# Two of the five row additions of two image tiles moved from VectorE to GpSimd, in a vision-tower kernel on eight cores

## The chip, the cores and the metric

The kernel runs on all 8 cores of one Trainium2 chip. Each core gets 16 of the 128 images and the same weights; no core talks to another. The metric is the time in microseconds on the device of the slowest core. The engines are named as the profile names them: PE is TensorE (PEld its weight loads), DVE is VectorE, ACT is ScalarE, POOL is GpSimd, SP is SyncE, which here only issues transfers.

## What is computed

Cut to what matters here, for images of 64x64 pixels with 128 channels:

```python
y = depthwise_conv3x3(x, conv_w) + conv_b                 # x: 128 images, 64 x 64 x 128, f32
h = mean over windows of 8 x 8 pixels of y                # 64 tokens an image
h = concat(cls_tok, h)                                    # 65 tokens
h = h + mix(layernorm(h))      # projection to 4 streams, 3 stages: causal FFT convolution, product with a stream
xn = layernorm(layernorm(h))
o[e] = gelu(xn @ W1[e] + b1[e]) @ W2[e] + b2[e]           # 8 experts, hidden 512
h = h + layernorm(xn' + sum of the top 2 experts, weighted)
```

Convolution and window mean are both linear, so the kernel never forms the convolved image. It sums the pixels of each window, keeps the sums that differ at the window's edges apart, multiplies them with coefficients made from the nine taps, and lets nine small matrix products add the neighbours' edges.

## The kernel before

**Tiles and groups.** A tile `t` is 128 windows (two images), a row `r` of it one of the eight pixel rows of each window: 128 partitions x 1024 f32 (512 KB). A core has 8 tiles. They are worked on in 5 groups of 1, 2, 2, 2 and 1 tiles (`GROUP_TILES`), so tile 0 is group 0, tiles 1 and 2 are group 1, tiles 3 and 4 group 2.

**A tile on DVE.** "rows": five additions of whole rows (`PLAN_ALL`, `add_rows`, L1187), each 128x1024: number 0 adds row 3 onto row 1, number 1 row 4 onto row 2, number 2 row 5 onto row 1, number 3 row 6 onto row 2, and number 4 row 2 onto row 1. Tiles 4, 5 and 6 have three of the additions done by accumulating transfers which POOL issues (L694, "issue_sum"), and two on DVE. Then "cols" (L1205, 4 instructions), "whole" (L1216, 4) and "terms" (L1230 and L1233). After "terms" the tile's convolution can run on PE, nine products (`convolve`, stage "conv", matmul form spread_sb,terms).

**A group.** After its last conv a group goes through "pooled" (ACT, by_ch), "pool_T" (L864) and "proj" (wc,by_ch) on PE, "h0", "stats0" (DVE, L1091 to L1102), "std0" (POOL, a power -0.5 at L630) and "xp" (ACT). Then three mixing stages of "dft" (PE, xp,dft_sb), "products" (DVE, L1296 and L1304), "idft" (PE, prod,idft_sb) and "y" (DVE, L1309), "h1" (DVE), "std1" (POOL, L630 and L634), "xhat" (ACT), "xhat_T" (PE, L902), "xn" (ACT, xn_hi and xn_f), "xn_lo" (DVE, L1322), "gate" (PE, wg,xn_f), "top2" and "confs" (DVE), and the experts: "ffn1" (PE), "gelu" (ACT, hid), "ffn2" (PE, w2s,hid), "scale" (ACT), "add" (POOL, L707). In group 0 ffn1 is xn_f,w_stage, in two halves to an expert; POOL also makes a low part of each expert's weights ("split_lo", L687, 128x512) and a product for the class token ("cls_hid", L683), and PE has "cls_ffn2" (w2s,cls_hid), one block to an expert, which the token's path alone needs. While group 0 has nothing for PE, "warm" products (wc,ident_sb) fill it.

**Ring.** Rows lie in `xb`, a ring of 20 places. SP issues the loads in a fixed order (tile 0, constants, tiles 1 and 2, expert weights, tiles 3 to 7), and before a load it waits until the place's last user is through: for rows 0, 1 and 7 that tile's "terms", for the others the addition that read them.

**Order.** Each engine runs its instructions in a fixed order. `order_of_stages` makes it ahead of time: it plays all stages of `stage_graph` with a cost in ns written beside each, and always takes next the stage that could start first (with `urgency`, `SHIFT` and `PATIENCE` as ties and allowances). So a changed cost or engine of one stage can change the order of all engines everywhere after it. Waits are on semaphores that count finished instructions; `added(t, n)` is the count that addition n of tile t brings.

## Time and profile before

| | us |
|---|---|
| median of 3 runs | 262.03 (261.97 to 262.37) |
| the profiled execution, its own time | 261.06 |
| its span, slowest core (core 1) | 259.0 |
| spans of the 8 cores | 253.6 to 259.0 |
| PE busy | 215.0 (83%) |
| DVE busy | 165.3 (64%) |
| POOL busy | 98.5 (38%) |

The span runs from the first to the last instruction of the core; the execution's own time has 2.1 us more around it. The shares are averages over stretches with different limits, so they say little about one place. All rows below are of core 1.

### The profile page before, as it was taken

Reading aid. Unit: us, or ns where it says so; the run is one execution under the profiler, and the core shown is the slowest. Engines: PE = TensorE matmul, PEld = TensorE weight load, DVE = VectorE, ACT = ScalarE, POOL = GpSimd, SP = SyncE. Lnnn points to the kernel's source line nnn. Section 1 sums busy time; section 2 is a strip of 40 time slices with the busy share of each in tenths; the row PEclk is TensorE's granted clock in tenths of the full one; section 3 lists DMA queues with packets and bytes.
Section 4 is the critical chain, followed back from the end, with each engine's and each line's share of the span. In section 5 each row is a group of like instructions: output and inputs, shape, how many; then the busy total and the mean of one; then the engine's idle time right before and its main releaser. Section 6 shows DMA issues by size and latency. Waiting matters only on the chain.

```text
span 259.0 us, 4701 instructions; the slowest of 8 cores (253.6 to 259.0 us)
## 1 busy us (share of the span) xinstructions
PE 215.0 (83%) x1659; PEld 196.1 (76%) x1659; DVE 165.3 (64%) x473; ACT 111.9 (43%) x309; POOL 98.5 (38%) x131
## 2 busy tenths in 40 slices
PE   0039949999689999299999896999999999999960
PEld 0015948899588877199979895879999999989850
DVE  0035998999995878788996999898650534231000
ACT  0005405003884600451544154664249856568740
POOL 0000783015699538910512037611112452124433
PEclk9999999999999999869999997999999999999996
DMA  3999997999999998999999900210000000000000
GB/s 74 221 283 263 361 327 240 314 269 316 216 339 350 326 330 202 176 187 261 285 269 271 235 13 0 94 20 3 0 4 0 1 12 11 3 0 0 17 7 10
DMA packets 15927, 40.87 MB, mean 158 GB/s; under 512 B 3072, under 2 KB 5152, under 8 KB 15904
## 3 DMA queue, kind: packets, MB, share of 16 engines
q1 hardware_dynamic: 11600, 33.14, 41.7%
q0 software_dynamic: 1296, 4.72, 10.0%
q10 hardware_dynamic: 3008, 2.71, 4.5%
q8 instruction: 13, 0.21, 0.3%
q14 instruction: 10, 0.08, 0.1%
HBM read 40.03 MB, written 0.53 MB: 157 GB/s over the span
## 4 chain that ended last, share of the span: by engine, by line
PE 44%; DVE 22%; DMA 15%; issue 6%; POOL 4%; ACT 4%; ACTq 4%; POOLq 0%; DVEq 0%
PE bank L721 43%; DMA xb<-in_x 15%; DVE xb L1187 6%; DVE xb L1205 4%; DVE xb L1216 2%; ACT hid L926 2%; ACTq L955 2%; POOL rstd L630 1%; DVE prod L1296 1%; DVE terms L1233 1%; ACTq L574 1%; POOL xb L694 1%; DVE terms L1230 1%; DVE bn L1091 1%; DVE prod L1304 1%
## 5 line engine op out<-in xcount | busy, mean ns | idle before, releaser
L926 ACT ACTIVATE hid<-bank,b1s 128x256 f32<-128x256 f32 (+2 forms) x160 | 57.5, 435 | 47.7 <-PE bank L721 45.3
L721 PE MATMUL bank<-w2s,hid 128*128 128x128 f32 x512 | 64.7, 275 | 1.0 <-ACT scaled L926 1.0
L721 PEld LDWEIGHTS bank<-w2s,hid 128*128 128x128 f32 x512 | 60.8, 192 | 1.2 <-ACT hid L926 1.2
L707 POOL TENSOR_TENSOR acc<-acc,scaled 128x256 f32<-128x256 f32 (+1 forms) x40 | 28.9, 724 | 67.1 <-ACT scaled L926 66.0
L1187 DVE TENSOR_TENSOR xb<-xb 128x1024 f32<-128x1024 f32 x31 | 39.7, 1290 | 6.0 <-DMA xb<-in_x 5.7
L721 PE MATMUL bank<-xn_hi,w_hi 128*128 128x256 f32 x96 | 32.1, 334 | 0.9 <-ACT hid L926 0.4
L1205 DVE TENSOR_TENSOR xb<-xb 128x384 f32<-128x384 f32 (+2 forms) x32 | 29.2, 911 | 0.7
L721 PE MATMUL bank<-xn_lo,w_hi 128*128 128x256 f32 x96 | 27.6, 288 | 0.0
L721 PE MATMUL bank<-xn_hi,w_lo 128*128 128x256 f32 x96 | 27.6, 288 | 0.0
L721 PE MATMUL bank<-wc,ident_sb 128*128 128x128 f32 x220 | 26.9, 276 | 0.0
L721 PEld LDWEIGHTS bank<-wc,ident_sb 128*128 128x128 f32 x220 | 25.7, 192 | 0.7 <-issue 0.7
L721 PE MATMUL bank<-spread_sb,terms 128*128 128x128 f32 (+2 forms) x144 | 21.1, 305 | 5.3 <-DVE terms L1233 5.2
L721 PEld LDWEIGHTS bank<-spread_sb,terms 128*128 128x128 f32 x144 | 19.5, 206 | 6.6 <-DVE terms L1233 6.1
L926 ACT ACTIVATE scaled<-bank,conf 128x128 f32<-128x128 f32 x64 | 21.1, 379 | 7.2 <-PE bank L721 6.8
L721 PEld LDWEIGHTS bank<-xn_hi,w_hi 128*128 128x128 f32 x96 | 19.1, 199 | 3.2 <-ACT hid L926 1.6
L630 POOL TENSOR_TENSOR rstd<-rstd,neg_half 128x2 f32<-128x2 f32 (+2 forms) x10 | 10.2, 1024 | 28.4 <-DVE shift L1102 28.3
L721 PE MATMUL bank<-hid 128*128 128x384 f32 (+1 forms) x10 | 6.4, 818 | 17.2 <-DMA ln_bc<-in_ln_b 17.2
L721 PE MATMUL bank<-xn_f,w_stage 128*128 128x129 f32 (+1 forms) x128 | 17.9, 280 | 2.9 <-ACT hid L926 2.9
L721 PEld LDWEIGHTS bank<-xn_lo,w_hi 128*128 128x128 f32 x96 | 19.1, 199 | 0.7 <-issue 0.7
L721 PEld LDWEIGHTS bank<-xn_f,w_stage 128*128 128x128 f32 x128 | 15.9, 192 | 4.2 <-issue 3.0
L721 PEld LDWEIGHTS bank<-xn_hi,w_lo 128*128 128x128 f32 x96 | 18.9, 197 | 0.0
L721 PEld LDWEIGHTS bank<-hid 128*128 128x128 f32 x10 | 3.1, 317 | 20.0 <-DMA ln_bc<-in_ln_b 17.2
(131 smaller groups left out, 330.6 us busy)
## 6 DMA issues: line engine op xcount, KB each, us to landing
xb<-in_x SPq DMA_DIRECT2D x39, 512.0 KB, 12.6
xb<-in_x SPq DMA_DIRECT2D x24, 256.0 KB, 14.9
xb<-in_x POOLq DMA_DIRECT2D x9, 512.0 KB, 8.5
xb<-in_x ACTq DMA_DIRECT2D x8, 256.0 KB, 16.0
w_stage<-in_w SPq DMA_DIRECT2D x8, 256.0 KB, 14.6
w2s<-in_w SPq DMA_DIRECT2D x8, 256.0 KB, 14.7
spread_sb<-in_whole SPq DMA_DIRECT2D x1, 576.0 KB, 3.3
out_dram<-ot ACTq DMA_DIRECT2D x6, 64.0 KB, 2.1
```

The source lines that it names most:

```text
L574: eng.dma_start(xb[p0:p0 + blocks * HALF, n, :], windows[first:first + blocks, r, half * HALF:(half + 1) * HALF])\
L630: eng.tensor_tensor(rstd[:, 0:n, 0:nt], rstd[:, 0:n, 0:nt], neg_half[:, 0:n, 0:nt], ALU.pow)\
L694: eng.dma_start(xb[:, place(g, dst), :], windows[first:first + BLOCKS, src, half * HALF:(half + 1) * HALF], accum_op=ALU.add).then_inc(x_s ...
L707: eng.tensor_tensor(acc[:, g % 2, 0:nt], acc[:, g % 2, 0:nt], scaled[:, k % 2, 0:nt, :], ALU.add)\
L721: return nc.tensor.matmul(o, lhsT, rhs, start=start, stop=stop)
L926: return nc.scalar.activation(o, i, f, **kw)
L955: eng.dma_start(dst, src).then_inc(S["consts_loaded"], 16)
L1091: last = V.bn_stats(bn6[:, t, :], src[:, t, :])
L1187: V.tensor_tensor(d, d, a, ALU.add).then_inc(S["rows_added"], 1)
L1205: V.tensor_tensor(d, d, a, ALU.add).then_inc(S["cols_added"], 1)
L1216: V.tensor_tensor(d, d, a, ALU.add).then_inc(S["whole_added"], 1)
L1230: V.tensor_tensor(out4[:, :, 0:2, :], rows[:, :, 0:2, :], coef4[:, :, 0:2, :], ALU.mult)\
```

## The change

In tiles 1 and 2 the additions number 1 and 3 (rows 4 and 6 onto row 2) are done by POOL instead of DVE. They count on a semaphore of their own, and `stage_graph` gives them a cost of 2400 ns on POOL in place of 1225 ns on DVE. Addition 4 still runs on DVE and waits for POOL's number 3.

```diff
+POOL_TILES = (1, 2)
+POOL_ROWS = (1, 3)
...
+def on_pool(t, n):
+    return t in POOL_TILES and n in POOL_ROWS
...
-                put("DVE", 1225, w, "rows", t, n, after + [("rows", t, b) for b in earlier])
+                on_pool = t in POOL_TILES
+                after += [("pool_rows" if on_pool and b in POOL_ROWS else "rows", t, b) for b in earlier]
+                if on_pool and n in POOL_ROWS:
+                    put("POOL", 2400, w, "pool_rows", t, n, after)
+                else:
+                    put("DVE", 1225, w, "rows", t, n, after)
...
+                if stage == "pool_rows":
+                    (dst, src), earlier = row_plan(g)[k]
+                    for before in earlier:
+                        eng.wait_ge(S["pool_rows_added"], added(g, before))
+                    for r in (src,) if earlier else (dst, src):
+                        eng.wait_ge(x_row[place(g, r)], XROW * landings(g, r))
+                    d, a = xb[:, place(g, dst), :], xb[:, place(g, src), :]
+                    eng.tensor_tensor(d, d, a, ALU.add).then_inc(S["pool_rows_added"], 1)
...
                 for before in earlier:
-                    eng.wait_ge(S["rows_added"], added(t, before))
+                    eng.wait_ge(S[rows_name(t, before) + "_added"], added(t, before))
```

The orders change with it. On POOL, in the part before group 0's experts (L630 and L649 are the power, L634 and L653 the product behind it, L687 and L706 split_lo), before:

```order
22 L630 TENSOR_TENSOR cls_rstd<-cls_rstd,neg_half 128x2
23 L634 TENSOR_TENSOR cls_shift<-cls_rstd,cls_shift 128x2
24 L630 TENSOR_TENSOR rstd<-rstd,neg_half 128x1
25 L630 TENSOR_TENSOR rstd<-rstd,neg_half 128x2
26 L634 TENSOR_TENSOR shift<-rstd,shift 128x2
27 L687 TENSOR_TENSOR w_lo<-w_stage,w_hi 128x512 x3
```

and of the change (L715 is the new addition):

```order
22 L649 TENSOR_TENSOR cls_rstd<-cls_rstd,neg_half 128x2
23 L653 TENSOR_TENSOR cls_shift<-cls_rstd,cls_shift 128x2
24 L715 TENSOR_TENSOR xb<-xb 128x1024
25 L649 TENSOR_TENSOR rstd<-rstd,neg_half 128x1
26 L715 TENSOR_TENSOR xb<-xb 128x1024 x3
27 L649 TENSOR_TENSOR rstd<-rstd,neg_half 128x2
28 L653 TENSOR_TENSOR shift<-rstd,shift 128x2
29 L706 TENSOR_TENSOR w_lo<-w_stage,w_hi 128x512 x2
```

All four additions stand ahead of group 0's std1 (row 27), with std0 (row 25) between the first and the other three.

On PE, around the convolution of tile 2 (spread_sb,terms; xn_f,w_stage is ffn1 of group 0, w2s,hid its ffn2), before:

```order
48 L721 MATMUL bank<-xn_f,w_stage 128x129 x4
49 L721 MATMUL bank<-w2s,hid 128x128 x4
50 L721 MATMUL bank<-xn_f,w_stage 128x129 x4
51 L721 MATMUL bank<-w2s,hid 128x128 x4
52 L721 MATMUL bank<-xn_f,w_stage 128x129 x4
53 L721 MATMUL bank<-w2s,hid 128x128 x4
54 L721 MATMUL bank<-xn_f,w_stage 128x129 x2
55 L721 MATMUL bank<-spread_sb,terms 128x32x4
```

and of the change:

```order
47 L748 MATMUL bank<-b2s,confT 128x128
48 L748 MATMUL bank<-xn_f,w_stage 128x129 x4
49 L748 MATMUL bank<-w2s,hid 128x128 x4
50 L748 MATMUL bank<-xn_f,w_stage 128x129 x2
51 L748 MATMUL bank<-spread_sb,terms 128x32x4
```

Four halves of ffn1 (x2 each) and two ffn2 blocks that stood ahead of tile 2's convolution now stand behind it.

On PE, where group 2 comes to its experts (L902 and L929 are xhat_T, spread_sb,terms is the convolution of tile 6, wg,xn_f the gate), before:

```order
244 L721 MATMUL bank<-w2s,hid 128x128 x16
245 L902 MATMUL bank<-ident_sb,xhat 128x128 x2
246 L721 MATMUL bank<-spread_sb,terms 128x32x4
247 L721 MATMUL bank<-spread_sb,terms 128x32x5
248 L721 MATMUL bank<-spread_sb,terms 128x32x4 x2
249 L721 MATMUL bank<-spread_sb,terms 128x32x5
250 L721 MATMUL bank<-spread_sb,terms 128x32x4
251 L721 MATMUL bank<-spread_sb,terms 128x32x5
252 L721 MATMUL bank<-spread_sb,terms 128x32x4 x2
253 L721 MATMUL bank<-wg,xn_f 128x8 x2
254 L721 MATMUL bank<-xn_hi,w_hi 128x256
```

and of the change:

```order
242 L748 MATMUL bank<-w2s,hid 128x128 x8
243 L748 MATMUL bank<-spread_sb,terms 128x32x4
244 L748 MATMUL bank<-spread_sb,terms 128x32x5
245 L748 MATMUL bank<-spread_sb,terms 128x32x4 x2
246 L748 MATMUL bank<-spread_sb,terms 128x32x5
247 L748 MATMUL bank<-spread_sb,terms 128x32x4
248 L748 MATMUL bank<-spread_sb,terms 128x32x5
249 L748 MATMUL bank<-spread_sb,terms 128x32x4 x2
250 L929 MATMUL bank<-ident_sb,xhat 128x128 x2
251 L748 MATMUL bank<-wg,xn_f 128x8 x2
252 L891 MATMUL bank<-ident_sb,by_ch 128x128 x2
253 L748 MATMUL bank<-xn_hi,w_hi 128x256
```

The transpose of group 2 has gone from ahead of tile 6's convolution to behind it.

## Rows read from the trace of the kernel before

**Rows 1.** Windows of core 1: window, length, busy (x instructions), PE clock, DMA share, GB/s

```profile
38.00:60.00 22.00, 21.54 (x179) 20.38 (x180) 20.81 (x68) 3.91 (x9) 3.73 (x6) 1.00 0.89 277
60.00:78.00 18.00, 14.52 (x122) 13.85 (x121) 17.46 (x31) 12.80 (x37) 14.56 (x13) 1.00 0.98 285
78.00:104.00 26.00, 25.53 (x196) 20.62 (x196) 19.48 (x57) 8.04 (x22) 17.17 (x22) 1.00 0.96 300
104.00:111.00 7.00, 2.04 (x10) 1.60 (x9) 5.48 (x20) 2.67 (x6) 6.65 (x10) 0.79 1.00 176
165.00:259.00 94.00, 83.23 (x689) 79.11 (x688) 37.79 (x149) 54.11 (x161) 30.16 (x48) 0.98 0.04 9
```

**Rows 2.** Timeline of PE: start, length, engine, line, form, [idle before <- releaser]

```profile
77.94 2.42 PE L721 MATMUL bank<-spread_sb,terms 128*128 128x128 f32 x18 [1.16 <-DVE terms L1233]
...
107.67 0.44 PE L902 MATMUL bank<-ident_sb,xhat 128*128 128x128 f32 x2 [3.56 <-ACT xhat L926]
...
110.53 0.58 PE L721 MATMUL bank<-xn_hi,w_hi 128*128 128x256 f32 x1 [0.28 <-DVE xn_lo L1322]
```

**Rows 3.** Timeline of DVE, 41 to 60

```profile
41.28 1.22 DVE L1187 TENSOR_TENSOR xb<-xb 128x1024 f32<-128x1024 f32 x1
42.42 0.29 DVE L1091 BATCH_NORM_STATS2 bn<-h 128x6 f32<-128x128 f32 x1
44.21 1.22 DVE L1187 TENSOR_TENSOR xb<-xb 128x1024 f32<-128x1024 f32 x1
46.10 0.42 DVE L1296 TENSOR_TENSOR prod<-bank,filt_re 128x256 f32<-128x256 f32 x1
50.96 1.35 DVE L1205 TENSOR_TENSOR xb<-xb 128x1152 f32<-128x1152 f32 x1
59.13 0.55 DVE L1233 TENSOR_TENSOR terms<-xb,coef_all 128x384 f32<-128x384 f32 x1
```

**Rows 4.** Timeline of POOL and DVE, where both work at once

```profile
61.45 1.63 POOL L687 TENSOR_TENSOR w_lo<-w_stage,w_hi 128x512 fp32r<-128x512 f32 x1 [3.13 <-ACT w_hi L926]
61.87 2.30 DVE L1187 TENSOR_TENSOR xb<-xb 128x1024 f32<-128x1024 f32 x1
82.60 1.27 POOL L687 TENSOR_TENSOR w_lo<-w_stage,w_hi 128x512 fp32r<-128x512 f32 x1
82.73 1.16 DVE L1099 TENSOR_SCALAR rstd<-mv 128x2 f32<-128x2 f32 x1
```

**Rows 5.** Timeline of POOL, one addition of 128x256 by itself

```profile
136.75 0.73 POOL L707 TENSOR_TENSOR acc<-acc,scaled 128x256 f32<-128x256 f32 x1 [3.36 <-ACT scaled L926]
```

**Rows 6.** Line L574, loads of xb issued 39.9 to 40.5, then 41.0 to 41.9

```profile
L574 SPq DMA_DIRECT2D xb<-in_x x1: 1032/1032/1032, 39.9 to 39.9; - x1
...
DMA to landing us min/median/max: 8.8/8.8/8.8
...
L574 SPq DMA_DIRECT2D xb<-in_x x2: 692/693/694, 41.0 to 41.7; - x2
...
DMA to landing us min/median/max: 9.6/9.9/10.2
```

**Rows 7.** Timeline of PE, blocks of group 0

```profile
71.70 1.06 PE L721 MATMUL bank<-w2s,hid 128*128 128x128 f32 x8
72.59 1.06 PE L721 MATMUL bank<-xn_f,w_stage 128*128 128x129 f32 x8
...
101.33 2.78 PE L721 MATMUL bank<-w2s,cls_hid 128*1 128x128 f32 x24
```

**Rows 8.** Timeline of PE, ACT and DVE, 157 to 162

```profile
157.79 0.44 PE L902 MATMUL bank<-ident_sb,xhat 128*128 128x128 f32 x2 [1.48 <-ACT xhat L926]
158.94 4.07 PE L721 MATMUL bank<-spread_sb,terms 128*128 128x128 f32 x18 [0.71 <-DVE terms L1233]
158.73 0.56 ACT L926 ACTIVATE xn_f<-bank,ln_bc,ln_gc 128x256 f32<-128x256 f32 x1
160.88 0.42 DVE L1322 TENSOR_TENSOR xn_lo<-xn_f,xn_hi 128x256 fp32r<-128x256 f32 x1
```

## What the change will do to the time

> **What bounds the kernel now.** I read the windows by stage first. DVE is busy 20.81 of 22 us from 38 to 60 and 17.46 of 18 us from 60 to 78 [rows 1]: there it works through tiles 1 and 2, and PE waits 1.16 us for tile 2's terms before its convolution at 77.94 [rows 2]. From 78 to 104 PE itself is full, 25.53 of 26 us [rows 1]: mixing of group 1, the rest of group 0's experts and the class token's blocks, in one fixed order. Then PE has a real hole, 3.56 us before the transpose at 107.67 among others, and group 1's experts start at 110.53 [rows 2]. Behind that PE is the busiest engine to the end, 83.23 of the last 94 us [rows 1], with its matmuls one after another and gaps of a fraction of a microsecond at the activations of the last group. So the time is about (start of group 1's experts) + (PE's work behind it), and the start hangs on DVE up to tile 2's terms and on PE from there. A shift of the start by 1 us is worth about 1 us at the end, and the later loads shift with it, because SP waits for the terms of the tiles before.
>
> **What one addition costs on either engine.** On DVE a row addition is recorded with 1.22 us, and the next instruction begins 1.14 us after it did (41.28 to 42.42) [rows 3], so one addition less is worth 1.14. On POOL the trace has none of 128x1024. Alone, 128x256 took 0.73 us [rows 5] and 128x512 took 1.27 us [rows 4]: 0.54 us for 256 elements more, so 1.27 + 2 x 0.54 = 2.35 us for 1024. I take that; the bounds are 1.27 (the shorter row itself) and 2.54 (twice it).
>
> Do the two run side by side? At 61.45 POOL's 128x512 starts and takes 1.63 us, ending at 63.08; DVE's addition beside it takes 2.30 us, and 2.30 - 1.22 = 1.08 us is about the time that POOL needed. At 82.60 POOL has a 1.27 us instruction, to 83.87, and a DVE instruction of two elements a partition, begun at 82.73, ends at 83.89 after 1.16 us [rows 4]. So the one that comes second stands until the first is through; a small one too. This is the mechanism by which I judge the change: it takes 4 x 1.14 = 4.6 us off DVE and puts 4 x 2.35 = 9.4 us on a path where DVE is shut out, save for DVE instructions that read PSUM and so have one input in SBUF (products, y) and for DVE's idle time, of which there is almost none.
>
> The Trainium skill says the same, and more sharply (SBUF — State Buffer, "SBUF: two separate sides"): VectorE with two SBUF inputs and GpSimd reading SBUF use one shared port pair under an exclusive lock, held for a whole instruction, and the loser blocks. The trace agrees with that in the two pairs just named. Read as "nothing of the 9.4 us hides", the sum up to tile 2's terms would be +4.8 us; the sum by rows below has +1.8.
>
> **Step A, DVE until tile 1's terms.** POOL's first addition stands behind the class token's statistics, as DVE's at 41.28 did [rows 3].
> - Tile 1, number 1: POOL about 41 to 43.3. In the old order DVE had its own addition there. The statistics of group 0, begun at 42.42 before [rows 3], are held by POOL and end some 0.5 us late, at 43.7.
> - Tile 1, number 3: POOL has group 0's short power first, then this one, 44.4 to 46.8. DVE's next addition, at 44.21 before [rows 3], now starts at 46.8: +2.6.
> - Tile 2, number 1 needs row 4, the fourth load, issued at 39.9, landed 8.8 us later, 48.7 [rows 6]. POOL 48.7 to 51.1. DVE's products, at 46.10 before [rows 3] and so 48.7 now, read PSUM and take two times 0.42 us to 49.5; what follows them waits to 51.1: +1.6, so +4.2. Tile 1's number 3 is no longer here: -1.14, so +3.0.
> - Tile 2, number 3 needs row 6, issued at 41.7 and landed 10.2 later, 51.9 [rows 6]. POOL 52.7 to 55.1, behind tile 1's addition 4. The columns, at 50.96 before [rows 3], start at 55.1: +4.1.
>
> From there to the end of tile 1's terms nothing is new: 59.13 + 0.55 [rows 3] + 4.1 = 63.8. **A = +4.1 us.** Bounds: if POOL and DVE did not touch each other, -2.3; if nothing hid, 9.4 - 2.3 = +7.1.
>
> **Step B, tile 2.** DVE had 18.2 us from there to 77.9 [rows 2], with POOL's weight splits between, which remain. Two additions go: -2.3. Tile 2's terms end at 77.9 + 4.1 - 2.3 = 79.7: **A + B = +1.8 us**. B is bounded by -2.3 and, because group 0's gate is now behind tile 1's convolution and DVE may have to wait for its bias, 0.
>
> **Step C, PE behind tile 2's convolution.** Four halves of ffn1 and two ffn2 blocks have moved behind it. Two rows give a block: ffn2 begins at 71.70 and the next, one expert's ffn1, at 72.59, so 0.89 us [rows 7]; four halves and two ffn2 blocks are 4 x 0.89 = 3.6 us. Three instead of five of the class token's blocks stand ahead of the last idft: three of them took 2.78 us [rows 7], 0.93 each, so -1.9. As PE is full from 78 to 104, this lies on the path: **C = +1.7 us**. Group 1's experts would start at 110.53 + 1.8 + 1.7 = 114.0. The two blocks of the class token moved behind it only fill the hole at 107.67. Bounds: 0 (if group 1's waits for DVE and ACT take it up) and +3.6.
>
> **Step D, group 2.** Before, the transpose ran at 157.79, then tile 6's convolution from 158.94 for 4.07 us, and under it ACT and DVE made xn [rows 8]. Now the transpose stands behind the convolution. What was under it is bared: transpose to end of xn_f is 159.29 - 157.79 = 1.5 us, and DVE's low part follows, 0.42 us [rows 8], and the gate about as long again with the hand-over between: 2.5 together. Against that, tile 6's terms come some 0.6 us earlier, because one of its columns additions has moved ahead of the statistics. The convolution took 4.07 us here against 2.42 us for tile 2's [rows 2, 8], so up to 1.65 us may come back if the hole before it is shorter. I take a bit more than half of 2.5. **D = +1.5 us**, between 0 and +2.5.
>
> **Sum.** 4.1 - 2.3 + 1.7 + 1.5 = +5.0 us. The profiled execution took 261.06 us, so 266.1; the median of the runs is 0.97 us above it, so 262.03 + 5.0 = **267.0 us**.
>
> The expert weights' splits, group 0's additions on POOL and the accumulating transfers come 2 to 5 us later; they are not on the path as long as group 1's std1 finds POOL free. The loads are covered by a DMA that is 0.89 to 1.00 busy up to 111 [rows 1] and are queued ten microseconds deep [rows 6], so tile 3's later start costs nothing by itself.
>
> **Rivals.**
> 1. *The additions on POOL are hidden and DVE wins.* For it: POOL was busy only 3.73 of 22 us from 38 to 60 [rows 1]. It needs the two pairs of [rows 4] to be chance. Then A = -2.3 and B = -2.3, C and D stay: -4.6 + 1.7 + 1.5 = -1.4, or -3 if D goes: 260.6 to 259. It decides as soon as less than half of the 9.4 us is felt by DVE. Against it: both pairs fit to 0.1 us. Chance 0.12.
> 2. *The delay is taken up behind tile 2.* Terms late by 1.8, but PE's waits among the mixing stages and the hole of 3.56 us take up C and D's slack is larger than I think: within 0.5 us of before, 262. Chance 0.08.
> 3. *PE's hole moves and the clock falls with it.* Convolution 2 stands earlier in PE's order and waits longer. Around the hole of 3.56 us the granted clock was 0.79 over 104 to 111, where it is 1.00 from 78 to 104 [rows 1, 2]: part of that stretch ran at the lower of the two levels, 1.2 in place of 2.4 GHz. If that comes in the full stretch from 78 to 104, some 3 us are added, and if the output's scaling on POOL now stands just ahead of group 1's std1, 1 to 2 us more: 270 to 272. Chance 0.15.
> 4. My forecast, 264 to 269.5: chance 0.65.
>
> **How the numbers follow.** The likeliest is 267.0. The range reaches from 260.8 (rival 1 half true) to 271: it leaves out about 0.1 below and 0.08 above. Likeliest case's own range: 264 to 269.5. A measurement of this kernel tells about 0.2% (0.5 us) from no change. Faster by more than that: rival 1 and a little of rival 2, 0.14. Within: 0.06. Slower: 0.80.
>
> **What the profile after would show.** POOL's four additions at 2.3 to 2.5 us where POOL goes first and up to 1.2 us more where it waits for DVE, and beside them DVE instructions stretched by the same amount, the small ones above all (A). Tile 1's terms ending near 63.8 instead of 59.7, tile 2's near 79.7. On PE, an idle piece ahead of tile 2's convolution and all of group 0's moved blocks between it and the last idft (C). Group 1's experts starting near 114. At group 2 the convolution of tile 6 ahead of the transpose and a hole behind it (D). I am wrong if DVE's instructions next to POOL's additions keep their lengths, if tile 2's terms end before 77.9, or if PE shows idle time in the 78 to 104 stretch that swallows the moved blocks.

## The result: the change is slower, 271.8 us

| | median | range | ratio to before, 95% |
|---|---|---|---|
| before, same chip | 262.20 | 261.97 to 262.46 | |
| the change | 271.82 | 270.15 to 272.61 | 1.0362 [1.0318, 1.0407] |

The change costs 9.6 us where +5.0 was predicted, and 271.8 lies just above the range's end of 271.0. The direction was right, the size was not. Some executions are slow (one die at a lower clock and over 1% longer, or a time over 1.5% above the kernel's fastest): all ratios are of the fast ones alone, the medians in us take in the slow ones (one of the change's four, three of e13's six), and the profiles of e3, e5 and e8 are of slow ones.

To see where it went I cut each core's span at four marks that can be read in every trace: T0, T1 and T2 are the ends of the "terms" of tiles 0, 1 and 2 on DVE, X1 and X2 the starts of the first expert product (xn_hi,w_hi) of groups 1 and 2 on PE. Each number is the median over the 8 cores of the profiled execution, so a row does not add up exactly to its span.

| us | T0 | T0 to T1 | T1 to T2 | T2 to X1 | X1 to X2 | X2 to end | span |
|---|---|---|---|---|---|---|---|
| before | 36.2 | 23.0 | 18.2 | 32.5 | 49.5 | 96.4 | 256.6 |
| the change | 36.4 | 29.3 | 14.3 | 34.4 | 53.9 | 96.7 | 265.6 |
| difference | +0.2 | +6.3 | -3.9 | +1.9 | +4.4 | +0.3 | +9.0 |
| predicted | | A +4.1 | B -2.3 | C +1.7 | D +1.5 | 0 | +5.0 |

A and B together are +2.4 for the +1.8 predicted, C is +1.9 for +1.7. **By these medians D is the step that failed: +4.4 for +1.5.** Before, the eight cores lie between 49.2 and 49.9 us in that stretch, except core 1 with 52.7; all rows ahead of the prediction are core 1's. On core 1 alone the steps read differently: A +8.6, B -3.9, C +1.5, D +1.3, and X2 to the end +1.7. The last section comes back to that.

### The profile page after: what moved, and what is told of

It reads as the page before. It is cut to its first block, busy times and chain, and to the rows that moved or that the text cites. A ratio compares the mean times of both kernels' runs of the same rounds, so it can differ in the third digit from the quotient of the medians.

```text
span 269.4 us, 4701 instructions; the slowest of 8 cores (261.5 to 269.4 us)
## 1 busy us (share of the span) xinstructions
PE 218.8 (81%) x1659; PEld 200.5 (74%) x1659; DVE 166.5 (62%) x469; ACT 110.9 (41%) x309; POOL 102.5 (38%) x135
## 4 chain that ended last, share of the span: by engine, by line
PE 53%; DVE 16%; issue 7%; ACT 7%; DMA 6%; POOL 6%; ACTq 4%; POOLq 0%; DVEq 0%
PE bank L748 53%; DMA xb<-in_x 6%; DVE xb L1214 3%; ACTq L982 3%; ACT hid L953 3%; DVE xb L1232 2%; POOL rstd L649 1%; DVE prod L1331 1%; ACTq L593 1%; DVE xb L1243 1%; DVE cls_acc L1133 1%; DVE prod L1323 1%; POOL acc L734 1%; POOL ot L662 1%; DVE terms L1260 1%
## 5 line engine op out<-in xcount | busy, mean ns | idle before, releaser
L748 PE MATMUL bank<-w2s,hid 128*128 128x128 f32 x512 | 66.8, 281 | 1.0 <-ACT scaled L953 1.0
L748 PEld LDWEIGHTS bank<-w2s,hid 128*128 128x128 f32 x512 | 62.4, 196 | 2.4 <-ACT hid L953 1.2
L1214 DVE TENSOR_TENSOR xb<-xb 128x1024 f32<-128x1024 f32 x27 | 33.7, 1259 | 3.2 <-DMA xb<-in_x 2.9
L748 PE MATMUL bank<-xn_hi,w_hi 128*128 128x256 f32 x96 | 31.1, 324 | 1.3 <-ACT hid L953 1.2
L748 PE MATMUL bank<-wc,ident_sb 128*128 128x128 f32 x220 | 28.5, 286 | 0.0
L748 PEld LDWEIGHTS bank<-wc,ident_sb 128*128 128x128 f32 x220 | 27.2, 201 | 0.5 <-issue 0.5
L748 PE MATMUL bank<-xn_f,w_stage 128*128 128x129 f32 (+1 forms) x128 | 19.3, 293 | 3.0 <-ACT hid L953 3.0
L748 PEld LDWEIGHTS bank<-xn_f,w_stage 128*128 128x128 f32 x128 | 17.3, 205 | 4.2 <-issue 3.2
L1323 DVE TENSOR_TENSOR prod<-bank,filt_re 128x256 f32<-128x256 f32 x24 | 10.1, 421 | 11.6 <-PE bank L748 11.6
```

Source lines behind the costliest of these rows:

```text
L748: return nc.tensor.matmul(o, lhsT, rhs, start=start, stop=stop)
L1214: V.tensor_tensor(d, d, a, ALU.add).then_inc(S["rows_added"], 1)
L1323: V.tensor_tensor(prod[:, 2 * m:2 * m + 2, t], CHAIN[t][:, 0:2 * CH].rearrange("p (z c) -> p z c", z=2), f[:, k, :].unsqueeze(1).to_broadc ...
```

## The profile after

The windows of core 1, cut at the same stages, whose rows of before are [rows 1] (window, length, busy (x instructions) of PE, PEld, DVE, ACT and POOL, granted clock, DMA share, GB/s):

```profile
38.00:60.00 22.00, 17.54 (x98) 15.89 (x99) 19.52 (x44) 3.60 (x8) 12.13 (x8) 0.69 0.97 309
60.00:82.00 22.00, 19.61 (x166) 18.93 (x165) 18.46 (x50) 8.10 (x22) 7.94 (x8) 1.00 0.87 255
82.00:108.00 26.00, 25.73 (x209) 22.58 (x208) 17.88 (x51) 13.13 (x38) 17.57 (x25) 1.00 0.82 248
108.00:117.00 9.00, 4.76 (x36) 3.60 (x34) 6.58 (x19) 2.66 (x6) 8.50 (x13) 0.86 0.78 142
```

POOL went from 3.73 to 12.13 us of work in the first window. DVE is still busy 19.52 of 22 us in it, though two of its additions have gone: it is now busy standing still. The clock in that window is 0.69 where it was 1.00 (0.69 to 0.92 on the eight cores, where before has 0.90 to 1.00).

POOL's timeline there, core 1 (start, length, engine, line, form, [idle before <- releaser]):

```profile
40.69 2.35 POOL L715 TENSOR_TENSOR xb<-xb 128x1024 f32<-128x1024 f32 x1
...
44.64 2.35 POOL L715 TENSOR_TENSOR xb<-xb 128x1024 f32<-128x1024 f32 x1
48.50 2.34 POOL L715 TENSOR_TENSOR xb<-xb 128x1024 f32<-128x1024 f32 x1 [1.52 <-DMA xb<-in_x]
51.90 2.45 POOL L715 TENSOR_TENSOR xb<-xb 128x1024 f32<-128x1024 f32 x1 [1.06 <-DMA xb<-in_x]
```

An addition takes 2.34 to 2.45 us on POOL, where 2.35 was worked out from [rows 4, 5]. On four other cores the third one takes 2.65 to 3.32 us: there POOL waits for DVE, as the prediction had said it might. DVE's timeline beside it, which answers to [rows 3]:

```profile
40.77 2.35 DVE L1133 TENSOR_SCALAR cls_acc<-cls_h,cls_mv,cls_rstd 128x128 f32<-128x128 f32 x1 [0.29 <-POOL cls_shift L653]
43.04 0.33 DVE L1133 TENSOR_SCALAR prod<-cls_h,cls_mv,cls_rstd 128x128 f32<-128x128 f32 x1
...
45.04 0.17 DVE L1141 COPY lg<-bank 128x8 f32<-128x8 f32 x1 [0.99 <-PE bank L748]
45.25 0.17 DVE L1145 MAX8 top<-lg 128x8 f32<-128x8 f32 x1
...
45.72 1.29 DVE L1153 CAST top_f<-top_i 128x2 f32<-128x2 uint32 x1
...
48.52 2.42 DVE L1166 TENSOR_TENSOR eq<-eq,c 128x8 f32<-128x8 f32 x2
...
51.84 2.65 DVE L1331 TENSOR_TENSOR prod<-prod 128x128 f32<-128x128 f32 x2
...
67.68 0.55 DVE L1260 TENSOR_TENSOR terms<-xb,coef_all 128x384 f32<-128x384 f32 x1
```

Each of POOL's four additions has a DVE instruction, or a pair of them, that ends with it. A TENSOR_SCALAR of 128x128, 0.33 us a moment later, takes 2.35; a CAST of two elements takes 1.29, to 47.01, where POOL ends at 46.99; two operations on 8 elements take 2.42; two on 128x128 take 2.65 (0.49 elsewhere). In the middle of POOL's second addition a COPY out of PSUM and a MAX8 take their usual 0.17. The four held places are longer by 2.0, 1.1, 2.2 and 2.2 us than without a hold, 7.5 us together. So DVE isn't stopped as such: it stands at the first instruction that needs what POOL holds, with everything queued behind it. The Trainium skill (SBUF — State Buffer, "SBUF: two separate sides") has an exclusive lock that binds DVE instructions with two SBUF inputs and those in a two-port mode. The trace agrees with its length. Whether the TENSOR_SCALAR and the CAST, which have one SBUF tensor as input, ran in a two-port mode can't be read from it.

PE on core 1, which answers to [rows 2]:

```profile
51.20 0.38 PE L855 MATMUL bank<-ident_sb,cls_conf 128*8 128x128 f32 x1 [3.53 <-DVE cls_conf L1170]
...
77.77 0.68 PE L748 MATMUL bank<-xn_f,w_stage 128*128 128x129 f32 x4 [2.39 <-ACT hid L953]
82.59 2.42 PE L748 MATMUL bank<-spread_sb,terms 128*128 128x128 f32 x18
...
114.23 0.44 PE L929 MATMUL bank<-ident_sb,xhat 128*128 128x128 f32 x2 [3.13 <-ACT xhat L953]
```

PE waits 3.53 us for the class token's cls_conf, which stood in DVE's queue behind the pair of 2.42 us. Tile 2's convolution begins at 82.59 in place of 77.94, straight behind the ffn1 products ahead of it and 0.06 us after its terms.

**Group 1's hand-over, core 1.** POOL before, then in the change:

```profile
103.63 2.06 POOL L630 TENSOR_TENSOR rstd<-rstd,neg_half 128x4 f32<-128x4 f32 x1 [0.69 <-DVE shift L1102]
...
108.60 1.54 POOL L662 TENSOR_TENSOR ot<-ot,out_br 128x128 f32<-128x128 f32 x1
110.21 1.45 POOL L665 TENSOR_TENSOR ot<-ot,h 128x128 f32<-128x128 f32 x1
111.63 1.04 POOL L649 TENSOR_TENSOR rstd<-rstd,neg_half 128x4 f32<-128x4 f32 x1
```

Group 1's statistics on DVE end at 103.53 before and at 108.70 in the change. Before, POOL takes up std1 at 103.63. In the change it runs two steps of group 0's output scaling first and takes up std1 at 111.63, 2.9 us after its input, and xhat and the transpose at 114.23 wait for it. From PE's last idft of group 1 to X1 it is 9.2 us before and in e1 and e7, and 10.5 us in the change and in e2 (10.6 in e3), medians over the cores. From tile 2's convolution to that idft it is 23.2 us before and 23.8 in the change.

**Group 2's hand-over, core 0.** Before (PE, then ACT, then DVE):

```profile
156.13 0.44 PE L902 MATMUL bank<-ident_sb,xhat 128*128 128x128 f32 x2 [1.47 <-ACT xhat L926]
157.29 2.42 PE L721 MATMUL bank<-spread_sb,terms 128*128 128x128 f32 x18 [0.72 <-DVE terms L1233]
159.91 0.36 PE L721 MATMUL bank<-xn_hi,w_hi 128*128 128x256 f32 x1
...
156.61 0.56 ACT L926 ACTIVATE xn_hi<-bank,ln_bc,ln_gc 128x256 fp32r<-128x256 f32 x1 [0.53 <-PE bank L902]
157.07 0.56 ACT L926 ACTIVATE xn_f<-bank,ln_bc,ln_gc 128x256 f32<-128x256 f32 x1
159.75 0.47 ACT L926 ACTIVATE by_ch<-bank,cb 128x256 f32<-128x256 f32 x1 [1.35 <-PE bank L721]
...
159.23 0.42 DVE L1322 TENSOR_TENSOR xn_lo<-xn_f,xn_hi 128x256 fp32r<-128x256 f32 x1
```

And of the change:

```profile
163.53 4.07 PE L748 MATMUL bank<-spread_sb,terms 128*128 128x128 f32 x18 [3.33 <-DVE terms L1260]
167.44 0.38 PE L929 MATMUL bank<-ident_sb,xhat 128*128 128x128 f32 x2
169.07 0.61 PE L748 MATMUL bank<-wg,xn_f 128*128 128x8 f32 x4 [1.25 <-ACT xn_f L953]
169.71 0.37 PE L748 MATMUL bank<-xn_hi,w_hi 128*128 128x256 f32 x1
...
163.10 0.88 ACT L953 ACTIVATE xhat<-h,shift,rstd 128x128 f32<-128x128 f32 x2 [2.23 <-POOL shift L653]
167.64 0.47 ACT L953 ACTIVATE by_ch<-bank,cb 128x256 f32<-128x256 f32 x1 [3.66 <-PE bank L748]
168.01 0.56 ACT L953 ACTIVATE xn_hi<-bank,ln_bc,ln_gc 128x256 fp32r<-128x256 f32 x1
168.46 0.56 ACT L953 ACTIVATE xn_f<-bank,ln_bc,ln_gc 128x256 f32<-128x256 f32 x1
...
165.04 3.49 DVE L1214 TENSOR_TENSOR xb<-xb 128x1024 f32<-128x1024 f32 x3
169.05 0.42 DVE L1349 TENSOR_TENSOR xn_lo<-xn_f,xn_hi 128x256 fp32r<-128x256 f32 x1 [0.52 <-ACT xn_f L953]
```

Before, ACT makes xn_hi and xn_f (156.61 to 157.63) ahead of and under tile 6's convolution, and by_ch, which is the "pooled" of tiles 5 and 6 and needs that convolution, only behind them at 159.75. In the change by_ch stands **ahead** of xn in ACT's order: ACT idles 3.66 us for the convolution, and xn starts at 168.01. From the convolution's end to the first expert it was 0.2 us (157.29 + 2.42 to 159.91) and is 2.1 us (163.53 + 4.07 to 169.71). The convolution itself takes 4.07 us in place of 2.42 (granted clock 0.57 over 163.5 to 167.5, 1.00 over 157.3 to 159.5 before), after a hole of 3.33 us on PE. And measured from X1 (110.35 before, 115.97 after on this core) it begins 0.6 us later, at +47.6 in place of +46.9. 1.9 + 1.65 + 0.6 is 4.2 us, this core's difference.

## The experiments

The ratios are to the kernel before on the same chip; the medians of before differed between chips (261.5 to 263.8), so ratios are compared, not times. The edits are cut to the lines that do the work; e6, e11 and e14 are edits of the kernel before, e8's is shown against e1, all others are edits of the change.

| kernel | ratio, 95% | T0 to T1 | T1 to T2 | T2 to X1 | X1 to X2 |
|---|---|---|---|---|---|
| the change | 1.0362 [1.0318, 1.0407] | 29.3 | 14.3 | 34.4 | 53.9 |
| e1 old order, additions on POOL | 1.0148 [1.0070, 1.0226] | 29.8 | 16.9 | 32.5 | 50.5 |
| e2 new order, additions on DVE | 1.0360 [1.0270, 1.0451] | 23.7 | 19.3 | 35.6 | 54.1 |
| e3 new order, 16 columns on POOL | 1.0148 [1.0059, 1.0238] | 22.6 | 14.3 | 34.4 | 54.2 |
| e7 old order, 16 columns on POOL | 0.9959 [0.9925, 0.9994] | 22.7 | 16.9 | 32.5 | 49.7 |
| e8 old order, tile 1's two alone | 1.0006 [0.9966, 1.0046] | 24.2 | 18.7 | 32.5 | 49.8 |

### The order and the engine, apart (e1, e2, e3)

e1: every engine keeps the order of before, and the four additions are taken out of DVE's list and put into POOL's.

```diff
-POOL_TILES = (1, 2)
+POOL_TILES = ()
 ORDER = order_of_stages()
+POOL_TILES = (1, 2)
+moved = [(t, n) for t in POOL_TILES for n in POOL_ROWS]
+ORDER["DVE"] = [s for s in ORDER["DVE"] if not (s[0] == "rows" and s[1:] in moved)]
+pool.insert(pool.index(("std0", 0, 0)), ("pool_rows", 1, 1))
+at = pool.index(("std0", 0, 0)) + 1
+pool[at:at] = [("pool_rows", t, n) for t, n in moved[1:]]
```

> The engine alone: every engine keeps the order of before, only the four additions leave DVE and stand on POOL where the change has them (one before group 0's std0, three behind it). Theory L (POOL's additions shut DVE out, about 8 to 9 us to tile 1's terms, of which about 4 come back by tile 2's terms): tile 1's terms end near 68 instead of 59.7 on core 1, tile 2's near 82; C and D, which are order, are gone, so +4.5 to +6.5 us in all. Theory O (the new order of PE, ACT and DVE is what costs, the engine move little): within 1 us of before. Theory K (PE's half clock after its wait for the class token's confidences is what costs): PE still waits there, so as L.

e2: every engine keeps the order of the change, and the additions go back to DVE at the places where the order had them.

```diff
+POOL_TILES = ()
+ORDER["POOL"] = [s for s in ORDER["POOL"] if s[0] != "pool_rows"]
+for t, n, ahead_of in ((1, 1, ("stats0", 0, 0)), (1, 3, ("rows", 1, 4)), (2, 1, ("rows", 2, 2)), (2, 3, ("rows", 2, 4))):
+    dve.insert(dve.index(ahead_of), ("rows", t, n))
```

> The order alone: every engine has the order of the change, but the four additions are done by DVE, next to the additions that they were between before. Theory L: DVE is not shut out, tile 2's terms end near 78 to 79; what stays is the order (C and D, 2.8 us, and what came behind group 2, 1.7 us): +2 to +4.5 us. Theory O: +8 us or more, as the change itself. Theory K: PE does not wait for DVE at the confidences, so as L.

e3: the change, and POOL adds 16 of the 1024 columns; the rest of the four additions is left out.

```diff
-                    d, a = xb[:, place(g, dst), :], xb[:, place(g, src), :]
+                    d, a = xb[:, place(g, dst), 0:16], xb[:, place(g, src), 0:16]
```

> The change with POOL's four additions over 16 of the 1024 columns; the sums of rows 4 and 6 over the other 1008 columns are left out. Order, waits and everything else are those of the change. POOL then holds nothing for long. Theory L: tile 1's terms end near 57.5, tile 2's near 73 to 76; with C, D and the rest of the order (+4.5) the time is -1 to +2 us against before. Theory O: still +7 to +9 us. Theory K: PE's wait is gone as well, as L; it is told from L by the run with more products ahead of that wait.

e1 and e3 both came at 1.0148, e2 at 1.0360. So the engine alone (e1) costs 1.5%, and the new order costs 3.6% even with no addition on POOL, as much as the change. The two do not add up, and none of the theories holds as put: by L, e2 should have cost at most 4.5 us (it cost over 9) and e3 at most 2 (it cost about 4); by O, e1 should have cost at most 1 us and e3 7 or more.

With the additions made nearly free (e3) the stretch T0 to T2 falls from 43.6 to 36.9 us: **6.7 us of the 9.4 us of POOL's work were felt by DVE**. The prediction's sum implied 6.4 (4.6 + 1.8). Up to T2 the mechanism and its size hold. e3 is also 4.3 us under before's 41.2 there, so the new order is good if the additions are gone. If they come back to DVE (e2) the stretch is 43.0, 6.1 us more than in e3, where four additions of 1.14 us are 4.6, and T2 to X1 grows as well, to 35.6: on five of the eight cores tile 2's convolution starts 1.8 to 2.2 us after its terms, because PE isn't through with what stands ahead of it. From T0 to X1 that makes 78.6 us in e2, 78.0 in the change and 73.7 before. An order made for one assignment of the work costs about as much here, if the work is then assigned otherwise, as the hold does in the old order (79.2 in e1).

### The clock behind cls_conf (e4)

28 of group 0's warm products, which stood behind the class token's transpose, are put ahead of it, into the wait of 3.53 us.

```diff
+late = [s for s in pe if s[0] == "warm" and pe.index(s) > pe.index(("cls_confT", 0, 0))][-28:]
+pe = [s for s in pe if s not in late]
+at = pe.index(("cls_confT", 0, 0))
+pe[at:at] = late
```

> The change with 28 of the 110 filling products of PE moved ahead of the transpose of the class token's confidences, where PE waited 3.5 us, taken from those behind it. Theory K (half clock and the queue of filling products behind that wait make 2 to 4 us of tile 1's 8.5 us delay): DVE's waits for the idft (0.53, 1.54, 0.36 us) shrink, tile 1's terms end at 64.5 to 66 instead of 68.2, and the time is +5.5 to +7.5 us against before. Theory L alone (the port is the whole of it): the time stays at +8.5 to +10 us.

1.0439 [1.0346, 1.0532]; T0 to T1 28.0 us, 1.3 less than in the change, and T1 to T2 16.5, 2.2 more. The kernel as a whole isn't faster, so this gives back nothing of the 9.6 us. But the run doesn't price the clock: the low stretch moved rather than went. From 38 to 60 the eight cores have 0.87 to 1.00 in place of 0.69 to 0.92, from 60 to 78 0.71 to 0.91 in place of 0.92 to 1.00. What the low clock costs between T0 and T2 stays open; what moving it gave back in T0 to T1 is 1.3 us.

### The transpose alone (e5, e6)

e5: in the change, the transpose of group 2 back ahead of tile 6's convolution. e6: the kernel before, with the transpose behind the convolution.

```diff
 PE = ORDER["PE"]
+PE.remove(("xhat_T", 2, 0))
+PE.insert(PE.index(("conv", 6, 0)), ("xhat_T", 2, 0))          # e5; e6 has index + 1
```

> The change with one stage moved on PE: the transpose of group 2 ahead of tile 6's convolution, as it was before; all else as in the change. By the medians over the eight cores of the profiles so far, the stretch from group 1's first expert to group 2's first took 49.5 us before and 53.9 to 54.2 us in every run with the new order. Theory D (the transpose behind the convolution bares the way to xn, 3.5 us from tile 6's terms to the experts more than before): the stretch falls to 50 to 51 us, and the time to +5.5 to +7 us against before. Rival, the loads (tile 6 and 7 come later because tile 3's terms do, and PE waits for them anyway): the stretch stays at 53 us or more, the time at +8.5 us or more.

> The kernel before with only that one stage moved the other way: group 2's transpose behind tile 6's convolution. Theory D: +3 to +4.5 us. Rival, the loads: no change, within 1 us.

e6: 1.0062 [1.0032, 1.0092], X1 to X2 51.7, +2.2 us; on the cores whose convolution stayed at 2.42 us it is 51.2 to 51.8. This is the price at which D had put the bared transpose (2.5 before deductions). e5: 1.0357 [1.0301, 1.0414], X1 to X2 54.3, nothing back. The theory that D is the swapped transpose alone falls with e5.

### How much the additions themselves weigh (e7, e8)

e7 is e1 with e3's 16 columns (the rest left out). e8 is e1 with tile 1's two additions alone:

```diff
-    POOL_TILES = (1, 2)
+    POOL_TILES = (1,)
```

> The engine alone in the old order, with POOL's four additions over 16 of 1024 columns; the sums of rows 4 and 6 over the other 1008 columns are left out. Against the run in the old order with whole additions it shows what POOL's hold of the port costs, since order and waits are the same. Theory L: tile 0's terms to tile 1's 21 to 23 us instead of 29.7 (medians over the cores), tile 1's to tile 2's 15 to 16; the time -2.5 to -4 us against before. If the hand-over between the engines and the class token's waits were the cost, the first stretch would stay over 26 us and the time at +2 us or more.

> The engine alone in the old order, but only tile 1's two additions on POOL; tile 2's are on DVE again. Theory L: each addition on POOL costs DVE what of its 2.35 us is not under a wait and gives back 1.14: tile 0's terms to tile 1's 24 to 25.5 us (23.0 before, 29.7 with all four), tile 1's to tile 2's 18 us as before; the time +1 to +2.5 us. If PE's half clock behind the wait for the confidences is what costs most, that wait is already there with tile 1's alone, and the stretch is 27 us or more, the time +3.5 us or more.

T0 to T1 goes from 29.8 (e1) to 22.7 (e7) in the old order: 7.1 us for four additions. With tile 1's two alone it is 24.2, 1.2 above before, and the time can't be told from before's. Most of A is tile 2's two additions, which then stand in tile 1's stretch. And additions that cost next to nothing bring 0.4% (0.1 to 0.8): with T0 to T2 1.6 us shorter, that is about all that could be won here in the old order.

### Where D sits (e9, e15)

Both kernels join two orders at group 1's first expert, where all engines have the same stages behind them in either. e9: the change up to there, the order of before behind. e15: the order of before up to there (as e1), the change's behind.

```diff
+def from_mark_on(engine, mark, other):
+    own = ORDER[engine]
+    head = own[:own.index(mark) + 1]
+    ORDER[engine] = head + [s for s in other[engine] if s not in head]
+for engine, mark in (("PE", ("ffn1", 1, (0, 0))), ("ACT", ("gelu", 1, (0, 0))), ("DVE", ("confs", 1, 0)), ("POOL", ("issue_sum", 6, 1))):
+    from_mark_on(engine, mark, order_of_before())                # e9; e15 the other way round
```

> The change, with the order of before on every engine from group 1's first expert on; up to there the order and the additions on POOL stay as in the change. Theory D2 (the failed step: the new order between group 1's and group 2's first expert costs 4.4 us, whatever happens ahead of it): that stretch takes 49.5 to 50.5 us, as with the old order, in place of 53.9, and the time is 3.5 to 4.5 us under the change's, 267.3 to 268.3. Rival D3 (the stretch is longer because the groups come later against the loads and tile 3 to 6's work on DVE, not because of its order): 53 to 54 us and 271 to 272.

> The order of before up to group 1's first expert on every engine, with the four additions on POOL there (as e1), and the order of the change behind it. If the whole cost of D is in the order behind group 1's first expert: 53 to 54 us between the first experts of groups 1 and 2 where e1 had 50.5, and a time 3 to 4 us above e1's 267.0. Rival (it needs the new order ahead of it, too): 50.5 to 51.5 us and a time within 1 us of e1's.

| | ratio, 95% | T2 to X1 | X1 to X2 |
|---|---|---|---|
| the change | 1.0362 [1.0318, 1.0407] | 34.4 | 53.9 |
| e9 | 1.0242 [1.0162, 1.0323] | 34.4 | 50.9 |
| e1 | 1.0148 [1.0070, 1.0226] | 32.5 | 50.5 |
| e15 | 1.0286 [1.0241, 1.0331] | 32.5 | 53.6 |

The stretch follows the order behind group 1's first expert and nothing ahead of it, in both directions: 50.9 and 50.5 with the old one, 53.9 and 53.6 with the new one. D is in the order of that stretch; rival D3 falls. It is the order also with the clock taken out: on the cores whose convolution of tile 6 took 2.42 us the median is 49.5 us in e9 (four cores) and 49.9 in e1 (five), and 53.5 in e15 (three), so 3.6 to 4.0 us. e9 lies above its forecast of 49.5 to 50.5 because on its other four cores that convolution took 3.5 to 4.1 us.

### The clock in D (e10, e13)

Warm products ahead of tile 6's convolution: 26 in e10, 13 in e13.

```diff
 PE = ORDER["PE"]
+at = PE.index(("conv", 6, 0))
+PE[at:at] = [("warm", 0, WARM)] * 26                              # e13: 13
```

> The change, with 26 more of group 0's warm products (3.0 us of PE at full clock, results not used) in PE's order directly ahead of tile 6's convolution, where PE stands idle for 3.3 us. Theory K2 (a part of the 4.4 us is the clock, which falls in that hole so that tile 6's convolution takes 3.4 to 4.1 us in place of 2.42): the convolution takes 2.42 us on all cores, the stretch between the first experts of groups 1 and 2 goes from 53.9 to about 52.3 and the time from 271.8 to about 270.3. Rival (the products at a lower clock, or in the way of the convolution, cost what they save): within 0.5 us of the change, convolution still over 3.4 us.

> The change with 13 warm products ahead of tile 6's convolution, at 0.223 us each (measured in e10: 26 took 5.8 us) 2.9 us, inside the 3.3 us in which PE stands idle there. Theory K2 (the clock falls in that hole): tile 6's convolution takes 2.3 to 2.4 us on nearly all cores in place of 3.4 to 4.1, the stretch between the first experts of groups 1 and 2 goes from 53.9 to about 52.4, the time 1.5 us under the change's. Rival: the convolution is short but its gain is swallowed by the wait for xn behind it (1.25 us after the transpose does not depend on it, so it should not be); then the stretch stays at 53.5 or more.

In e10 I had mis-sized the product: a stage is two matmuls in the trace, 0.22 us at full clock, so 26 took 5.8 us and overran the hole. The convolution fell to 2.32 us on all cores, and X1 to X2 rose to 54.7 (ratio 1.0296 [1.0219, 1.0374]). e13 fits: 1.0228 [1.0166, 1.0290], X1 to X2 53.2. PE and DVE of e13, core 0:

```profile
158.26 3.07 PE L751 MATMUL bank<-wc,ident_sb 128*128 128x128 f32 x26
161.74 2.42 PE L751 MATMUL bank<-spread_sb,terms 128*128 128x128 f32 x18 [0.41 <-DVE terms L1263]
164.00 0.38 PE L932 MATMUL bank<-ident_sb,xhat 128*128 128x128 f32 x2
165.63 0.61 PE L751 MATMUL bank<-wg,xn_f 128*128 128x8 f32 x4 [1.26 <-ACT xn_f L956]
167.13 0.38 PE L751 MATMUL bank<-xn_hi,w_hi 128*128 128x256 f32 x1 [0.62 <-DVE xn_lo L1352]
...
163.26 3.48 DVE L1217 TENSOR_TENSOR xb<-xb 128x1024 f32<-128x1024 f32 x3
166.66 0.42 DVE L1352 TENSOR_TENSOR xn_lo<-xn_f,xn_hi 128x256 fp32r<-128x256 f32 x1
```

The convolution takes 2.42 us on all eight cores (granted clock 1.00 over 161.8 to 164.0 on core 0). In this stretch 0.7 of the 1.5 us saved (median 3.90 to 2.42) arrive: PE now waits 0.62 us for xn_lo, which stands behind three row additions of tile 7 (3.48 us) in DVE's queue, the next bound just behind. By the time the gain is larger than that: the ratio is 1.3% lower, 3.5 us, and the intervals lie apart. But it rests on three executions each, on two chips, the medians of the cores' spans hardly differ (265.4 and 265.5), and e10's ratio is lower too though its stretch is longer. How much of the time the clock is worth stays open; what is shown is 0.7 us of the stretch. For the stretch itself e15 says the same as e13: three of its cores kept the convolution at 2.42 us with no fill at all and need 53.4 to 53.7 us.

### The parts of the hand-over (e12, e16, e17, e18)

e12: in the change, group 2's statistics ahead of tile 5's last two columns additions. e16: the transpose ahead of the convolution, xn_lo and top2 where they were among tile 7's additions. e17: e16 with 15 warm products ahead of the transpose. e18: e16 with e12's edit, and the last y and h1 ahead of tile 6's last columns addition.

```diff
+place_before("DVE", ("stats0", 2, 0), ("cols", 5, 2))           # e12, e18
+place_before("PE", ("xhat_T", 2, 0), ("conv", 6, 0))            # e16, e17, e18
+place_before("DVE", ("xn_lo", 2, 0), ("rows", 7, 1))            # e16, e17, e18
+place_before("DVE", ("top2", 2, 0), ("rows", 7, 2))             # e16, e17, e18
+place_before("DVE", ("y", 2, (2, 1)), ("cols", 6, 3))           # e18
+place_before("DVE", ("h1", 2, 0), ("cols", 6, 3))               # e18
```

> The change, with one stage put back on DVE: group 2's statistics ahead of tile 5's last two columns additions (1.15 us together), as before. Theory S (what makes group 2 late in the new order is that these statistics stand behind the two additions, so that xp, the first DFT, which PE waits 0.70 us for, and all of group 2's chain come later): the stretch between the first experts of groups 1 and 2 goes from 53.9 to 52.8 us and the time is 1 us under the change's. Rival P (PE's own order, two ffn1 blocks more ahead of the first DFT and the convolution of tile 5 between it and the first idft, holds the chain): 53.4 to 54 us, time within 0.6 us of the change's.

> The change, with group 2's hand-over as before: the transpose ahead of tile 6's convolution on PE (as e5), and on DVE the low part of xn ahead of tile 7's second row addition and top2 ahead of its third. Theory Q (three things make up the 4.4 us: the chain to xhat is 2.7 us late, the transpose is bared, and xn_lo stands behind three row additions of tile 7 in DVE's queue, so that e5 could not gain from the transpose): from the transpose to group 2's first expert 3.8 to 5.4 us in place of e5's 6.3, the stretch 52.5 to 53.3 where e5 had 54.3, the time 1 to 1.5 us under the change's. Rival (the hand-over is not what costs, as e5 had it): 53.8 or more.

> e16 with 15 warm products (3.3 us at full clock) in the 3.8 us in which PE waits for xhat. The clock then holds: tile 6's convolution 2.42 us, and with xn_lo early the first expert follows it at once. By theory Q with the clock on top: transpose to first expert 3.8 us as before, stretch 52.2 to 52.5, time 0.8 to 1.3 us under e16's. If e16 already has the convolution at 2.42 us on most cores, no difference.

> e16 with group 2's chain on DVE put back as well: its statistics ahead of tile 5's last two columns additions, and its last y and h1 ahead of tile 6's last columns addition. If DVE's queue makes the chain late (0.6 us by e12, 0.55 by the additions that no longer stand ahead of h1): the stretch 1.1 to 1.2 us under e16's, 51.4 to 52.1. If PE's order does (tile 5's convolution ahead of the first idft, two ffn1 blocks more ahead of the first DFT): within 0.4 us of e16's. What is left to e9's 50.9 is PE's and ACT's part in any case.

| | ratio, 95% | X1 to X2 | X2 to end |
|---|---|---|---|
| e12 | 1.0354 [1.0273, 1.0435] | 53.3 | 96.5 |
| e16 | 1.0375 [1.0327, 1.0424] | 54.3 | 97.7 |
| e17 | 1.0412 [1.0372, 1.0451] | 53.4 | 99.2 |
| e18 | 1.0375 [1.0294, 1.0457] | 54.7 | 97.8 |

Theory Q, as I had put it, falls: with the transpose and DVE's part back in place the stretch is as long as in e5. The trace of e16 says why, core 0 (ACT, then DVE, then PE):

```profile
161.88 0.88 ACT L965 ACTIVATE xhat<-h,shift,rstd 128x128 f32<-128x128 f32 x2 [2.22 <-POOL shift L665]
167.09 0.47 ACT L965 ACTIVATE by_ch<-bank,cb 128x256 f32<-128x256 f32 x1 [4.33 <-PE bank L760]
167.46 0.56 ACT L965 ACTIVATE xn_hi<-bank,ln_bc,ln_gc 128x256 fp32r<-128x256 f32 x1
...
168.50 0.43 DVE L1361 TENSOR_TENSOR xn_lo<-xn_f,xn_hi 128x256 fp32r<-128x256 f32 x1 [3.47 <-ACT xn_f L965]
...
162.81 0.59 PE L941 MATMUL bank<-ident_sb,xhat 128*128 128x128 f32 x2 [3.82 <-ACT xhat L965]
163.19 3.86 PE L760 MATMUL bank<-spread_sb,terms 128*128 128x128 f32 x18
168.53 0.61 PE L760 MATMUL bank<-wg,xn_f 128*128 128x8 f32 x4 [1.48 <-ACT xn_f L965]
```

The transpose is through at 163.4, and xn_hi begins at 167.46: ACT waits 4.33 us for the convolution's by_ch, which stands ahead of xn in its fixed order. DVE waits 3.47 us for xn, so xn_lo isn't held by tile 7 here. None of e5, e12, e16, e17 and e18 moved ACT's by_ch, and none brought the stretch's median under 53.3; e9, which moved it with the rest, did (50.9). That pair speaks for it, and the idle of 4.33 us names it, but by_ch was not moved by itself, so its share isn't measured.

What is left is the chain. In e5 and e16 the transpose begins 3.8 us after PE has run out of experts, against 1.47 us before; from X1 it is +47.9 us on core 0 of e16 (162.81 - 114.92) and was +45.8 (156.13 - 110.35). PE's last idft of the group is later by 1.7 us from X1 in the change (157.80 - 115.97 against 150.48 - 110.35), with two halves of ffn1 and one ffn2 block more ahead of the first dft and tile 5's convolution ahead of the first idft. DVE's place in it is worth 0.6 us at most: e12 took away the 0.70 us that PE waited for xp. e18 brought the transpose forward to +47.3, and ACT gave it back at by_ch. e17's fill brought tile 6's convolution to 2.32 us on all cores and the stretch 0.9 us under e16's, where 1.8 or more was forecast. None of e16, e17 and e18 is faster in time: X2 to end grew by 1.0 to 2.5 us, for a reason that stays open, and in e16 and e18 the stretch is no shorter either.

### The kernel before, with its holes filled (e11, e14)

```diff
+for count, ahead_of in ((28, ("xhat_T", 1, 0)), (8, ("gate", 1, 0)), (11, ("xhat_T", 2, 0))):   # e14: 14, 4, 6
+    at = PE.index(ahead_of)
+    PE[at:at] = [("warm", 0, WARM)] * count
```

> The kernel before, with more warm products on PE where it stands idle around the starts of groups 1 and 2: 28 ahead of group 1's transpose (3.4 us idle), 8 ahead of its gate (1.1 us idle), 11 ahead of group 2's transpose (1.5 us idle). If the clock theory holds (PE works at half clock for some 5 us behind group 1's hole: its ffn1 products of 256 columns take 0.21 us apart there and 0.12 us later), the first 24 of them save 24 x 0.095 = 2.3 us and the time goes from 262.2 to about 260, under both kernels. Rival (group 1's experts are held by what ACT or DVE deliver, or the products end late and delay the transposes): 262 to 263.

> The kernel before with 14 warm products ahead of group 1's transpose (3.1 us into 3.4 to 3.6 us idle), 4 ahead of its gate (0.9 into 1.1) and 6 ahead of group 2's transpose (1.3 into 1.5). In e11, with twice as many, group 1's experts ran at 0.12 us a product from the first on, but began 2.5 us late. If the clock theory holds and the fills now fit: tile 2's terms to group 1's first expert 32.5 us as before, and from there to group 2's first expert 47.5 to 48 in place of 49.5 (e11 had 49.1 with fills 1.1 us too long at the second place), time 260 to 260.7 against 262.2, faster than both kernels. Rival (ACT or DVE deliver the experts' inputs no faster, or the short fills leave enough idle time for the clock to fall): 261.7 to 262.7.

e11: 1.0056 [1.0015, 1.0097], with products twice too long as in e10. e14: 0.9987 [0.9949, 1.0025], no difference. Group 1's experts did run at full clock from the first (their products 0.12 us apart in place of 0.21, the granted clock of their first 5 us on core 5 1.00 in place of 0.56), and tile 3's convolution came 5.4 us after X1 in place of 6.6 to 7.0. But X1 to X2 stayed at 49.4 us: PE of e14, core 5,

```profile
113.51 0.39 PE L725 MATMUL bank<-xn_hi,w_hi 128*128 128x256 f32 x1 [0.71 <-DVE xn_lo L1326]
...
118.87 2.63 PE L725 MATMUL bank<-spread_sb,terms 128*128 128x256 f32 x18
...
128.16 2.08 PE L725 MATMUL bank<-spread_sb,terms 128*128 128x128 f32 x15 [0.34 <-DVE terms L1237]
...
136.50 0.71 PE L725 MATMUL bank<-xp,dft_sb 128*128 128x128 f32 x4 [0.71 <-ACT xp L930]
```

now waits for tile 4's terms (0.34) and for xp (0.71), which it did not before. DVE is the bound right behind PE in that stretch, and what PE gains it waits off. No version found is faster than the kernel before beyond the measurement, except e7, which leaves work out.

## Why the prediction was wrong, step by step

**The cost of an addition, and that DVE feels it: right.** 2.34 to 2.45 us on POOL; 6.7 us of 9.4 felt (e3), 7.1 in the old order (e1, e7). Only the picture of what is held was too narrow, DVE instructions with two SBUF inputs: the second pair of [rows 4] was already a TENSOR_SCALAR with one SBUF tensor. Rival 1, the hidden additions, falls with e3.

**Step A +4.1, step B -2.3: the sum right to 0.6 us, the split not.** A came at +6.3 and B at -3.9. With the additions nearly free (e3) A is -0.4 where the prediction had taken 2.3 us off, and B is -3.9 with nothing on POOL in it: in the new order less leaves A and more leaves B. T1 to T2 is 14.3 there also in e3, and 16.9 in the old order (e1, e7). On core 1, for which the times were forecast, T1 came at 68.2 for 63.8, T2 at 82.5 for 79.7 and X1 at 116.7 for 114.0.

**Step C +1.7: the number right, in part by luck.** It measured +1.9, and it is the order: T2 to X1 is 34.4 with the new one even where the additions are nearly free (e3), and 32.5 with the old one, whether POOL adds (e1) or not. But the prediction had all of it between tile 2's convolution and the last idft, where it is +0.6. On core 1 the moved blocks brought 1.3 us of work (3.3 in, 2.0 out), and PE's waits among the mixing stages took up 0.7 of it, as rival 2 had it. The other 1.3 us lie behind the last idft, where the sum had nothing, "as long as group 1's std1 finds POOL free": std1 stands behind group 0's output scaling. Rival 3 had named that, at 1 to 2 us. No run moved std1 by itself; the trace and the orders point to it.

**Step D +1.5: wrong, it measured +4.4 by the medians.** The prediction put it as "2.5 bared", less 0.6 for earlier terms, less part of the 1.65 us "which may come back" from the convolution. (1) The bared part itself was about right, +2.2 in e6 and 1.9 on core 0. (2) The 4.07 us of tile 6's convolution, taken from core 1 [rows 8], was the exception: on the other seven cores of before it takes 2.42. There was nothing to come back on them; the new order made it 3.35 to 4.07 on all eight, a cost in place of a gain (0.7 us of the stretch by e13). (3) Terms were expected 0.6 us earlier; they came 0.6 later from X1, since group 2's chain ahead of them is late (its last idft by 1.7 us). (4) Of the order I had read only PE's. ACT's was as much at hand, and there by_ch of tiles 5 and 6 had gone ahead of group 2's xn, so that xn waits for the convolution wherever the transpose stands (4.33 us of ACT's time in e16). What that alone costs isn't measured. Shown is that the order behind X1 makes 3.6 to 4.0 us, and the filled hole 0.7.

**Rivals.** Rival 3, a clock that falls in PE's holes, was priced at 3 us between tile 2's convolution and group 1's experts. On core 1 the clock stayed at 1.00 from 82 to 108; in the hole behind it it is 0.86, where before has 0.79. It fell elsewhere, between 38 and 60 (0.69) and ahead of group 2, and filling the hole gave back 1.3 us of the first stretch (e4, lost again behind it) and 0.7 us of the second (e13). The other half of rival 3, POOL's output scaling ahead of std1, did happen, for 1.3 us. Rival 2 happens only for the 0.7 us named under C.

**Core 1.** It was also a fast core of before in A (21.7 us where the median is 23.0), and its 52.7 us in D were 3.2 above the median: 1.65 for its slow convolution, the rest for a transpose that came 1.5 us late. Measured on core 1 alone, A is +8.6 for +4.1 and D +1.3 for +1.5, so D's number would have looked right and A's wrong. That would be luck: the convolution that was slow on one core of eight before is slow on all eight in the change, and the forecast had it faster. A forecast from all eight cores would have seen how far core 1 lay off.

## What to carry to other kernels

Work moved from VectorE to GpSimd while VectorE is full is paid twice: here 9.4 us on GpSimd gave 4.3 us off VectorE and took 6.7 back, and in the old order it would have brought 0.4% even at next to no cost. When an order is planned from costs, a changed cost reshuffles every engine far behind the edit: nearly half of this loss (4.4 of 9.6 us) lies in a stretch that begins more than 50 us behind the last moved addition. Compare the planned orders of all engines at each hand-over, not of the busiest one alone, and check every duration that carries a term on all the cores before trusting one.

## What the runs showed of the hardware that I had not expected

- GpSimd's hold stops VectorE instructions with one SBUF tensor as input, however small (a CAST of two elements for 1.29 us, a TENSOR_SCALAR of 128x128 for 2.35 us; [rows 4] had shown one), but not all of them: a MAX8, whose input lies in SBUF, and a COPY from PSUM passed in 0.17 us in the middle of it.
- After the same hole of 3.3 us on PE the convolution took anything from 2.42 to 4.53 us, by core and execution, and on all eight cores of e13 2.42 once the hole was filled. The long hole isn't needed either: in the old order, where PE waits 1.5 us, makes the transpose and waits 0.7 us, it took 3.5 to 4.1 us on one core of before, three of e1 and four of e9, and 2.42 on the others.
- A convolution of 18 products takes 2.42 us after a short wait and 2.32 us with none, at a granted clock of 1.00 in either.
